# A graph kernel's max passes: the running state moves from PSUM to SBUF, a bias addition from VectorE to TensorE

## The diff under test

The state of the max passes lies in an SBUF tile `folded`. The product tile moves to the PSUM bank that the state held; TensorE puts the bias into it by a product of a row of ones with the bias row, and ScalarE copies it to `U`, two batches behind the transposition. ScalarE's work on tiles and the sorting's product on TensorE stand first in a batch. Two waits of VectorE on the state fall away; some small tiles are laid over others.

```diff
-        def max_pass(G, side, tiles, marks=None, ahead=None):
-            state = bank[3][:, 0:2 * D].rearrange("p (c f) -> p c f", c=2)
-            state2 = bank[6][:, D:2 * D]
+        def max_pass(G, folded, side, tiles, marks=None, ahead=None):
+            state, state2 = folded[:, 0:2, :], folded[:, 2, :]
...
-                    fill, evac = tiles.scalar(a)
+                    relu, evac, keep = tiles.scalar(a)
                     keep_state(-1)
-                    staged(a, NB, UB, [(0, keep_step(0))] + side.scalar(a, evac) + fill + [(0, keep_step(j)) for j in range(1, STEPS)]
+                    staged(a, NB, UB, evac + [(0, keep_step(0))] + relu + [(0, keep_step(1))] + keep + [(0, keep_step(2))]
                            + (ahead.scalar(a) if ahead else []))
...
-                self.turned, self.product = bank[7][:, 0:D], bank[7][:, D:2 * D]
+                self.turned, self.product = bank[7][:, 0:D], bank[3][:, 0:D]
...
-                def keep(i, b):
-                    v.wait_ge(c_mm.sem, c_mm.of(i, b, UB))
-                    v.tensor_tensor(U[:, i * UB + b, :], self.product, self.bias[:, :], ALU.add).then_inc(c_keep.sem, 1)
...
+                def keep(i, b):
+                    a.wait_ge(c_mm.sem, c_mm.of(i, b, UB))
+                    a.activation(U[:, i * UB + b, :], self.product, ACT.Copy).then_inc(c_keep.sem, 1)
+                return [(0, relu, NT)] if self.from_x else [], [(1, evac, NT)], [(2, keep, NT)]
...
-                    pe.wait_ge(c_keep.sem, c_keep.of(i, b - 1, UB))
+                    pe.wait_ge(c_hT.sem, c_hT.of(i, b - 1, UB))
...
                     pe.wait_ge(c_hT.sem, c_hT.of(i, b, UB))
+                    pe.wait_ge(c_keep.sem, c_keep.of(i, b - 1, UB))
+                    pe.matmul(self.product, ones[0:1, :], self.bias[0:1, :], start=True, stop=False)
                     for k in range(KC):
-                        m = pe.matmul(self.product, self.hT[:, k * P:(k + 1) * P], self.w[:, k, :], start=(k == 0), stop=(k == KC - 1))
+                        m = pe.matmul(self.product, self.hT[:, k * P:(k + 1) * P], self.w[:, k, :], start=False, stop=(k == KC - 1))
...
-                        v.wait_ge(c_state.sem, c_state.base + 2 * (n * STEPS + j) + 2)
...
-                return [multiply_tile, (0, self.sort.swap(pe, False)), turn_tile, (0, count)]
+                return [(0, self.sort.swap(pe, False)), multiply_tile, turn_tile, (0, count)]
...
+                folded = sb(g, "folded", [P, C, D])
```

More of the change, by code:

```diff
@@ L633, in __init__ @@
                 self.h, self.hT = sb(st, "h", [P, UB, D]), sb(st, "hT", [P, D])
-                self.turned, self.product = bank[7][:, 0:D], bank[7][:, D:2 * D]
+                self.turned, self.product = bank[7][:, 0:D], bank[3][:, 0:D]
             def vector(self, v):
-                def keep(i, b):
-                    v.wait_ge(c_mm.sem, c_mm.of(i, b, UB))
-                    v.tensor_tensor(U[:, i * UB + b, :], self.product, self.bias[:, :], ALU.add).then_inc(c_keep.sem, 1)
                 def add_bias(i, b):
                     v.tensor_tensor(X[:, i * UB + b, :], X[:, i * UB + b, :], self.to_x[:, :], ALU.add)
-                return [(1, keep, NT)] + ([(0, add_bias, NT)] if self.to_x is not None else [])
+                return [(0, add_bias, NT)] if self.to_x is not None else []
             def scalar(self, a):
@@ L653, in evac @@
                     a.activation(self.hT[:, :], self.turned, ACT.Copy).then_inc(c_hT.sem, 1)
-                return [(0, relu, NT)] if self.from_x else [], (1, evac, NT)
+                def keep(i, b):
+                    a.wait_ge(c_mm.sem, c_mm.of(i, b, UB))
+                    a.activation(U[:, i * UB + b, :], self.product, ACT.Copy).then_inc(c_keep.sem, 1)
+                return [(0, relu, NT)] if self.from_x else [], [(1, evac, NT)], [(2, keep, NT)]
             def sync(self, sp):
@@ L943, in vector, with make @@
             def vector(self, v):
-                def make(to, key, width, j):
+                def make(to, key, width):
                     def stage(i, b):
@@ L959, in perm @@
                     self.sort.make_perm(v, i * UB + b - 20)
-                fillers = {0: [(0, perm)], 4: [(0, make(self.high, self.key_high, self.HIGH, 1))]} | self.sort.fillers(v, False)
-                fillers[1] = [(0, make(self.low, self.key_low, self.LOW, 0))] + fillers[1]
+                fillers = {0: [(0, perm)], 4: [(0, make(self.high, self.key_high, self.HIGH))]} | self.sort.fillers(v, False)
+                fillers[1] = [(0, make(self.low, self.key_low, self.LOW))] + fillers[1]
                 found = self.find(v)
@@ L1110, in count @@
                         self.turn_ranks(pe)
-                return [multiply_tile, (0, self.sort.swap(pe, False)), turn_tile, (0, count)]
-            def scalar(self, a, evac):
-                return [evac]
+                return [(0, self.sort.swap(pe, False)), multiply_tile, turn_tile, (0, count)]
             def close(self):
@@ L1143, in tensor @@
             def tensor(self, pe, turn_tile, multiply_tile):
-                return [multiply_tile, (0, self.sort.swap(pe, True)), turn_tile]
-            def scalar(self, a, evac):
-                return [evac]
+                return [(0, self.sort.swap(pe, True)), multiply_tile, turn_tile]
             def last_sync(self, sp):
@@ L1168, in __init__ @@
                 self.sort, self.fresh, self.node = sort, fresh, node
-                self.window, self.ti = (sb(st, n, [P, SL], I32) for n in ("window", "ti"))
+                self.window, self.ti = dst_ix[:, 0:SL], sb(st, "ti", [P, SL], I32)
                 self.a, self.b = (sb(st, n, [P, SL]) for n in ("a", "b"))
@@ L2249, in gnn_kernel @@
                 G = [sb(g, f"G{b}", [P, J, D]) for b in range(UB)]
-                end_row, end_col = sb(g, "end_row", [P, NT]), sb(g, "end_col", [P, NT])
+                folded = sb(g, "folded", [P, C, D])
+                end_row, end_col = row_reset[:, 0:NT], row_reset[:, NT:2 * NT]
                 sort = Sort(g)
@@ L2254, in gnn_kernel @@
                     marks = Marks(c, dst_ix, CH, reset, fix_ix, flag, degrees.hot[:, :].bitcast(F32), C)
-                    max_pass(G, degrees, LayerInput(c, w_m1a, v_m1, True), marks)
+                    max_pass(G, folded, degrees, LayerInput(c, w_m1a, v_m1, True), marks)
                 blocked = sb(g, "blocked", [P, P * C])
@@ L2259, in gnn_kernel @@
                     clear = Clear(c)
-                    max_pass(G, Sorting(sort, clear), LayerInput(c, w_m2a, v_m2, False), ahead=clear)
+                    max_pass(G, folded, Sorting(sort, clear), LayerInput(c, w_m2a, v_m2, False), ahead=clear)
                 combine(G, U, w_m2b, v_g2, v_b2, True, Carry(G, blocked, 0))
@@ L2264, in gnn_kernel @@
                     spread = Spread(c, sort, row_marks.neq[:, 0:RP], row_marks.nearf[:, 1:RP + 1])
-                    max_pass(G, spread, LayerInput(c, w_m3a, v_m3, False, v_b3), row_marks, Ahead(sort, spread))
+                    max_pass(G, folded, spread, LayerInput(c, w_m3a, v_m3, False, v_b3), row_marks, Ahead(sort, spread))
                 combine_project(G, U, w_m3b, v_g3, Carry(G, blocked, 0), sort, find_empty)
```

## What the kernel has to compute

```python
def _pool_max(h, edge_src, edge_dst):
    pooled = jax.ops.segment_max(h[edge_src], edge_dst, num_segments=N)
    ...
h1 = relu(embeddings @ Wp1.T + bp1)
p1 = _pool_max(h1, edge_src, edge_dst)
x = relu(concatenate([embeddings, p1], axis=1) @ Wm1.T + bm1)
p2 = _pool_max(x, edge_src, edge_dst)
y2 = relu(concatenate([x, p2], axis=1) @ Wm2.T + bm2)
x = _layernorm(y2 + x, ln2_g, ln2_b)
p3 = _pool_max(x, edge_src, edge_dst)
y3 = relu(concatenate([x, p3], axis=1) @ Wm3.T + bm3)
x = _layernorm(y3 + x, ln3_g, ln3_b)
...   # the second layer is attention over the same edges
```

## Baseline

| what | before |
|---|---|
| time, median of 3 runs | 4884.67 us (4884.51 to 4887.03) |
| profiled execution, its own time | 4893.61 us |
| its span | 4891.9 us |
| busy: TensorE matmul, VectorE, ScalarE, GpSimd | 23%, 68%, 22%, 70% of the span |
| 2349 gathers of the max passes issued | from 80.8 to 3238.0 us |
| issue of a gather to its landing, median | 3.2 us |

### Its profile

One profiled execution on the slowest core, in us unless ns is written; L12 is line 12 of the kernel. 1 busy time (PEld: TensorE's weight loads), 2 busy tenths in 40 slices (PEclk: granted clock), 3 DMA queues, 4 the chain that ended last, 5 costly groups with the idle time before them and its releaser, 6 DMA issues. The chain is left out here.

```text
span 4891.9 us, 25454 instructions
## 1 busy us (share of the span) xinstructions
PE 1115.2 (23%) x4013; PEld 726.9 (15%) x4013; DVE 3329.4 (68%) x6532; ACT 1096.4 (22%) x2585; POOL 3444.2 (70%) x3612
## 2 busy tenths in 40 slices
PE   5444321115223302034222200039400000000005
PEld 4222211014111100023111100026200000000004
DVE  7888887645444444446455433348499999999996
ACT  5333322223222222233222222225100000000001
POOL 4777777766777777766777777764477777777754
PEclk7555555557555555566555555569755555555557
DMA  5666666656777777766666766654478777777764
GB/s 195 216 209 211 208 212 210 209 180 211 256 258 256 255 247 245 236 193 205 223 215 222 232 208 210 208 167 159 140 252 260 246 250 245 245 250 243 248 198 124
DMA packets 437314, 1070.64 MB, mean 219 GB/s; under 512 B 81068, under 2 KB 164411, under 8 KB 437150
## 3 DMA queue, kind: packets, MB, share of 16 engines
q0 software_dynamic: 203376, 598.29, 42.2%
q1 hardware_dynamic: 233774, 470.73, 26.0%
HBM read 650.36 MB, written 418.78 MB: 219 GB/s over the span
## 5 line engine op out<-in xcount | busy, mean ns | idle before, releaser
L539 POOL DMA_INDIRECT G<-tab,pass_lists x2349 | 2231.3, 950 | 726.8 <-issue 715.1
L559 DVE SCALAR_TENSOR_TENSOR G<-tail,pass_lists,G 128x256 f32<-128x256 f32 x1566 | 698.7, 479 | 1308.5 <-DMA G<-tab,pass_lists 1301.6
L1866 POOL DMA_INDIRECT kv<-kvtab,dst_ix x936 | 904.4, 966 | 331.2 <-issue 268.0
L600 ACT ACTIVATE tail<-G 128x512 f32<-128x512 f32 x783 | 471.0, 602 | 1771.9 <-DVE G L559 1729.5
L676 PE MATMUL tail<-weights,hT 128*128 128x256 f32 x588 | 304.9, 674 | 551.2 <-ACT hT L653 551.2
L602 ACT ACTIVATE wide<-G 128x256 f32<-128x256 f32 x783 | 296.8, 379 | 382.4 <-DVE G L559 371.2
L559 DVE SCALAR_TENSOR_TENSOR G<-wide,pass_lists,G 128x256 f32<-128x256 f32 x783 | 371.9, 475 | 0.8
L1980 ACT ACTIVATE wide<-weights 128x120 f32<-128x120 f32 x78 | 21.4, 274 | 1249.9 <-DVE weights L1968 1249.9
L2038 PE MATMUL trio<-ident,state 128*128 128x128 f32 x6 | 2.0, 430 | 1301.0 <-DVEq L2060 1301.0
L1898 DVE TENSOR_TENSOR kv<-kv,wide 128x3072 f32<-128x3072 f32 x78 | 260.9, 3344 | 18.3 <-DMA kv<-kvtab,dst_ix 18.3
L676 PEld LDWEIGHTS tail<-weights,hT 128*128 128x128 f32 x588 | 172.6, 324 | 634.2 <-ACT hT L653 607.8
(11 more groups left out here) (338 smaller groups left out, 3358.4 us busy)
## 6 DMA issues: line engine op xcount, KB each, us to landing
hist<-G SPq DMA_DIRECT2D x783, 384.0 KB, 3.0
G<-tab,pass_lists POOLq DMA_INDIRECT x2349, 3.2
ahist<-state SPq DMA_DIRECT2D x78, 408.0 KB, 3.9
qtab<-zeros SPq DMA_DIRECT2D x78, 384.0 KB, 4.3
weights<-qtab SPq DMA_DIRECT2D x59, 384.0 KB, 5.4
tab<-o SPq DMA_DIRECT2D x147, 128.0 KB, 2.3
kv<-kvtab,dst_ix POOLq DMA_INDIRECT x936, 3.9
h<-tab SPq DMA_DIRECT2D x98, 128.0 KB, 3.9
```

What stands on the lines that cost most here:

```text
L539: g.indirect_dma_start(G[b][:, k, :], None, tab, bass.IndirectOffsetOnAxis(src_ix[:, at:at + 1], 0)).then_inc(s_in[r].sem, 16)
L559: ins = v.scalar_tensor_tensor(out=G[b][:, k, :], in0=state2 if c == 2 else state[:, c, :], scalar=reset[:, at:at + 1], in1=G[b][:, k, :], ...
L600: a.activation(state, of[:, 0:2, :], ACT.Copy).then_inc(c_state.sem, 1)
L1866: g.indirect_dma_start(kvs[n % KB][:, k, :], None, kvtab, bass.IndirectOffsetOnAxis(dst_ix[:, at:at + 1], 0)).then_inc(s_kv[n % KB], 16)
```

## Forecast, written ahead of the run

GpSimd's gathers were taken to bound the max passes, so nothing comes back from VectorE; about 115 us of holds under folds, taken as 100 us of added time, gave 4985 us, range 4925 to 5090 us.

## Measured

The edit cost 1.7% of the run time.

The changed kernel takes 4968.74 us (median of 8 runs, 4966.1 to 4972.0) against 4885.86 us before (median of 8 runs, 4883.66 to 4887.58): slower by 82.9 us. The ratio is 1.017, with a 95% interval of 1.0159 to 1.0181.

A forecast was written before the change was run, and what follows sets the result against it.

The forecast's parts named there:

- GpSimd bounds the max passes, so work taken from VectorE gives nothing: Max passes: 2349 gathers keep GpSimd busy 2231.3 us and it waits for nobody; moving 147 bias additions off VectorE saves nothing.
- the sensitive moment: A gather's beginning, where alone contention stretches it; an addition starting 0.09 us after a gather's start left it at 0.95 us.
- A fold with two SBUF inputs holds a gather that starts under it: Max passes: a fold of 0.47 us reading two SBUF tiles holds gathers for perhaps 0.35 us.
- The sum: Max passes: 2349 gathers, 28% starting under folds, held 0.175 us on average: about 115 us, taken as 100.
- the two scans of 2.10 us: VectorE instructions in the earlier trace, lying over gather starts; they stretched gathers from 0.95 to 1.80 and 2.24 us.
- Folds somewhat shorter without PSUM: Max passes: folds may shorten when the state leaves PSUM, so 100 us was taken instead of about 115.
- a burst of three folds: Max passes: a waiting gather might have to let all three folds of a step pass, costing some 400 us.
- The folds might miss the sensitive moment: Max passes: gathers start in step with landings, folds miss their starts, time stays 4884 us; within 0.2% got 0.10.

## Afterwards

### Why the prediction was right, and what in its sum was not

The main cause is settled: with the state in SBUF a fold (VectorE's step of the running maximum) reads two SBUF tiles, and a gather on GpSimd that starts 0.05 to 0.35 us after such a fold is held until about 0.35 us after the fold's start. That is 76.6 us of extra in the gathers. Their busy time grew by 79.1 us in all (2231.3 to 2310.4 us), and since GpSimd sets the pace of the max passes, the kernel took 82.9 us more. With the state moved alone it took 4978.8 us, against 4895.81 us for the kernel before on the same chip; with the state kept in PSUM and the rest of the change (bias product on TensorE, copies on ScalarE, new order) it took 4899.08 us. With the state in PSUM and a second copy of it written into SBUF by ScalarE, it took 4894.35 us: it is VectorE's reading that counts, not ScalarE's writing.

- *GpSimd bounds the max passes, so work taken from VectorE gives nothing.* Right. The idle time before gathers was 726.8 us before and 726.3 us after, nearly all GpSimd's own issue. The bias addition moved to TensorE and ScalarE, with the state in PSUM, gave a ratio of 1.0007 (0.9997 to 1.0016): nothing that can be measured. Two small effects on gathers weren't foreseen. In the changed kernel 31 of the 49 additions to `X`, which read two SBUF tiles and which the prediction took as an example that missed the sensitive moment, now lie over a gather's start and cost 5.7 us (before: one, 0.12 us). The plain gather became 0.003 us shorter, 7.0 us in all, which outweighs that; it is luck that the two nearly cancel.
- *A fold with two SBUF inputs holds a gather that starts under it.* Right, shown by the state moved alone, by the change with the state put back, and by the third chain's state alone (4933.66 us), where gathers behind third folds grew by 38.6 us together and those behind the other two by 1.7 us. The Trainium skill, "SBUF — State Buffer", section "Who interferes with whom", states that a VectorE instruction with two SBUF inputs contends with a GpSimd instruction that reads SBUF; the traces agree. The Trainium skill, "SBUF — State Buffer", section "SBUF: two separate sides", says that whichever of the two starts first has the shared ports for its whole instruction while the other is blocked. The traces agree that one of the two waits, but not that it waits for the whole instruction: a gather goes on about 0.35 us into a fold of 0.48 us, a fold that waits for a gather is at most 0.07 us longer, and folds that began in the first 0.9 us of a gather took 0.49 us at most, as before.
- *The sum, 2349 gathers x 28% x 0.175 us = 115 us, taken as 100.* The mechanism was right and both factors were a little too large. In the changed trace 520 gathers (22%) start 0.05 to 0.35 us after a fold and carry 76.1 us of extra, 0.146 us each. The hold had been read from the two scans of 2.10 us as ending 0.1 us before the instruction does. Read as the folds are read here, by the gather's offset plus its extra, the scans' rows give 0.19 us (1.05 and 0.62 us behind the scan's start plus 0.85 and 1.29 us), and the same sum with 0.48 - 0.19 = 0.29 us gives about 78 us. A fold lets go about 0.13 us before its end, and the gathers that start in its first 0.05 us aren't held.
- *Folds somewhat shorter without PSUM.* Wrong, and it was luck that the discount it gave brought the figure nearer: 481 ns with the state in SBUF, 478 ns on average with it in PSUM. The Trainium skill, "VectorE: DVE Perf Modes", section "The TRN2 errata — SBUF-src ops pay a fixed extra latency per instruction", gives a smaller fixed cost from SBUF to SBUF than from PSUM to SBUF; for this instruction, whose other input was in SBUF all along, the trace shows no such gain.
- *A gather might have to let a burst of three folds pass, some 400 us.* It didn't: in the changed trace 24 gathers began 0.10 to 0.15 us after a fold that had another one right behind it (less than 0.02 us after its end), and they were held 0.21 to 0.25 us, like the others at that offset. No queued fold was waited for. The prediction gives no working for the 400 us.
- *The folds might miss the sensitive moment, then 4884 us.* They didn't: 391 gathers are more than 0.1 us longer than the plain 0.946 us, against 10 before. The folds follow landings, and the times to landing vary (2.7 to 7.2 us), so gathers start at all offsets, though not evenly: third folds catch nearly as many as the other two together.

### What to carry to other kernels

Where GpSimd issues indirect DMAs back to back and sets the pace, look at VectorE's inputs before moving a tile: with one of a fold's two inputs in PSUM the gathers ran undisturbed here, and the tile that moved to SBUF was paid by nearly every gather that started under its reader. A few long instructions with two SBUF inputs in the trace of the kernel before tell the size of it: their overlap with a gather's start, not with its body, is what to read, and when the gather goes on is its offset plus its extra. Reordering VectorE's other work can bring such an instruction over gather starts too, as it did with the additions to `X`. Two SBUF inputs aren't the only form: the first gather of the first pass starts under a cast with one input, from SBUF to SBUF, and is 0.37 us longer in both traces. And VectorE, which waited for gathered data for 1301.6 us, gave nothing back when work was taken from it.

### What the runs showed of the hardware that was not expected

- The contention goes both ways: one of the two waits, and about 0.07 us between the starts decides which. Of 119 gathers that start 0.04 to 0.10 us after a fold, 57 are held, and the other 62 make the fold longer instead (0.53 us at 1012.09, up to 0.55 us; at most 0.49 us before). What a fold loses so costs nothing that shows, what a gather loses is the whole loss.
- Only a short moment of a gather is sensitive, near its start. A fold that began 0.44 us into a gather and ran within it left it at 0.95 us; one that began 0.08 us before a gather stretched it to 1.22 us.
- ScalarE's copies take longer into SBUF than into PSUM: 630 ns (128x512) and 408 ns (128x256) in the changed kernel, where they took 602 and 379 ns before. It cost nothing that shows: ScalarE is busy 24% of the span, and with both copies made, into SBUF and into PSUM, the kernel took 4894.35 us against 4895.81 us.
